# Pairwise feature interaction on 1,024 rows: two batch halves of 512 become three parts of 256, 256 and 512

**Profile.** The page is one execution under the profiler, slowest core; times in us unless marked ns, Lnnn a source line. Parts: engine busy times, 40 slices in busy tenths (PEclk is TensorE's granted clock), DMA queues, the critical chain, the costliest instruction groups (busy, mean ns, idle before and its releaser), DMA issues.

```text
span 697.3 us, 8716 instructions
## 1 busy us (share of the span) xinstructions
PE 642.2 (92%) x3472; PEld 226.3 (32%) x3472; DVE 452.5 (65%) x390; ACT 64.5 (9%) x109; POOL 303.1 (43%) x324
## 2 busy tenths in 40 slices
PE   0157999999999999999999999999999999999997
PEld 0022333333333333333333333333333333334342
DVE  0033678787888788878678788788888888860000
ACT  0111101110000010000310100100000001001111
POOL 6777777777777761430677777700000000000000
PEclk9998999999999999999999999999999999999999
DMA  7112222222222231212122232211111111000000
GB/s 248 26 28 62 64 67 65 77 71 64 82 67 83 65 82 46 72 50 61 44 70 75 65 83 65 67 57 39 57 38 58 39 58 39 20 1 0 0 1 0
DMA packets 23466, 39.33 MB, mean 56 GB/s; under 512 B 7905, under 2 KB 8033, under 8 KB 23298
## 3 DMA queue, kind: packets, MB, share of 16 engines
q1 hardware_dynamic: 13186, 28.26, 12.9%
q0 software_dynamic: 10240, 10.51, 6.9%
HBM read 38.73 MB, written 0.00 MB: 56 GB/s over the span
## 4 chain that ended last, share of the span: by engine, by line
PE 86%; POOL 9%; issue 3%; ACT 1%; DMA 1%; DVE 0%
PE prod L201 48%; PE zsum L225 25%; PE prod L255 10%; POOL raw L169 9%; PE turned L184 3%; PE prod L208 1%; ACT h L309 0%; DMA idx<-ids 0%; DMA raw<-tbl,idx 0%; DVE y L331 0%; ACT emb L283 0%; ACT diag L281 0%; ACT y L313 0%
## 5 line engine op out<-in xcount | busy, mean ns | idle before, releaser
L331 DVE TENSOR_TENSOR y<-prod,emb 128x1024 f32<-128x1024 f32 x380 | 441.4, 1218 | 163.2 <-PE prod L201 161.9
L169 POOL DMA_INDIRECT raw<-tbl,idx x320 | 302.9, 946 | 150.0 <-issue 95.5
L201 PE MATMUL prod<-emb,kw 64*128 64x512 f32 x1520 | 364.4, 612 | 0.0
L201 PEld LDWEIGHTS prod<-emb,kw 64*128 64x128 f32 x1520 | 137.0, 187 | 208.4 <-issue 115.4
L225 PE MATMUL zsum<-y,cst 128*32 128x512 f32 x1560 | 190.6, 604 | 1.4 <-DVE y L331 1.4
L225 PEld LDWEIGHTS zsum<-y,cst 128*32 128x32 f32 x1560 | 41.8, 110 | 131.7 <-issue 83.9
L184 PE MATMUL turned<-cst,raw 128*128 128x128 f32 x160 | 28.0, 301 | 48.3 <-DMA raw<-tbl,idx 46.6
L281 ACT COPY diag<-turned 64x512 f32<-64x512 f32 x40 | 23.2, 580 | 429.8 <-PE turned L184 429.8
L255 PE MATMUL prod<-z,w_sb 128*128 128x512 f32 x112 | 48.6, 594 | 0.0
L184 PEld LDWEIGHTS turned<-cst,raw 128*128 128x128 f32 x160 | 17.9, 148 | 77.7 <-issue 42.2
L255 PEld LDWEIGHTS prod<-z,w_sb 128*128 128x128 f32 x112 | 21.1, 190 | 27.5 <-issue 27.5
(11 more groups left out here) (3 smaller groups left out, 0.3 us busy)
## 6 DMA issues: line engine op xcount, KB each, us to landing
kw<-kstream SPq DMA_DIRECT2D x78, 320.0 KB
raw<-tbl,idx POOLq DMA_INDIRECT x320
w_sb<-w SPq DMA_DIRECT2D x1, 1792.0 KB
w_sb<-w SPq DMA_DIRECT2D x1, 512.0 KB
idx<-ids SPq DMA_DIRECT2D x1, 160.0 KB, 2.6
cst<-consts SPq DMA_DIRECT2D x1, 95.0 KB, 2.9
z<-dense_t SPq DMA_DIRECT2D x1, 64.0 KB
w_sb<-w SPq DMA_DIRECT2D x1, 1.0 KB
```

The source lines that it names most:

```text
L169: pool.indirect_dma_start(raw[:, slot, t, EMBED * f:EMBED * (f + 1)], None, tables[field], bass.IndirectOffsetOnAxis(ap=idx[:, TPH * h + t ...
L201: last = pe.matmul(acc[:, f, :], w[rows, :], emb[rows, h, n, :], start=True, stop=True, tile_position=(EMBED * f, 0))
L331: dve.tensor_tensor(y[:, S % Y_RING, :, :], prod[S % PRODS][:, :, :], e, ALU.mult).then_inc(y_ready, 1)
```

**Timings so far.**

| | before |
|---|---|
| median of 3 runs | 700.37 us |
| the profiled execution's own time | 699.07 us |
| its span | 697.3 us |
| TensorE matmul busy | 642.2 us (92%) |
| TensorE weight load busy | 226.3 us (32%) |
| VectorE busy | 452.5 us (65%) |
| ScalarE busy | 64.5 us (9%) |
| GpSimd busy | 303.1 us (43%) |
| moved by DMA | 39.33 MB |

**Reference program.**

```python
# 1024 rows, 40 fields, 64 values each; ids differ for every row and field
e = jnp.stack([tbl_0[ids[:, 0]], ..., tbl_39[ids[:, 39]]], axis=1)
row, col = np.triu_indices(40, k=1)
z = jnp.einsum('bpk,epk,bpe->bp', e[:, row], kernel, e[:, col])   # 780 pairs, kernel 64 x 780 x 64
h = jnp.concatenate([z, dense_ctx], axis=1)
h = jnp.maximum(h @ W_top1 + b_top1, 0.0)
h = jnp.maximum(h @ W_top2 + b_top2, 0.0)
y = h @ W_top3
```

**Modification.** The batch is swept in three parts: rows 0 to 255, 256 to 511 and 512 to 1,023. All 20 blocks and 195 steps are gone through in each part, so the weights are streamed three times. In the two narrow parts a visit of the `prod` and `y` buffers holds two neighbouring steps of the same block n where there are two, so that VectorE's instruction still has up to 1,024 elements; an odd step out and a diag step are visits of their own. Rings, lag and batches of sums now count visits. Part 2 is as wide as a half was, and the dense layers still take halves of 512.

```diff
+PARTS = [(0, 256), (256, 256), (512, 512)]
...
+def visits_of(width):
+
+    visits, s = [], 0
+    while s < NSTEPS:
+        two = (width < HALF and s + 1 < NSTEPS and STEPS[s][0] == STEPS[s + 1][0] == "full"
+               and STEPS[s][1] == STEPS[s + 1][1] and (s + 1) % (GROUP // 2))
+        visits.append([s, s + 1] if two else [s])
+        s += len(visits[-1])
+    return visits
+
+
+def batches_of(visits):
+
+    batches = []
+    for v, steps in enumerate(visits):
+        if not batches or len(batches[-1]) == BATCHED or steps[0] % (GROUP // 2) == 0:
+            batches.append([])
+        batches[-1].append(v)
+    return batches
...
+def place(part):
+
+    start, width = PARTS[part]
+    h, col = divmod(start, HALF)
+    return h, slice(col, col + width), range(start // P, (start + width) // P)
...
-            for b in range(HALVES * BLOCKS):
-                h, n = divmod(b, BLOCKS)
+            for b in range(NPARTS * BLOCKS):
+                part, n = divmod(b, BLOCKS)
...
-                for t in range(TPH):
+                for i, t in enumerate(place(part)[2]):
...
+            def product(v):
+                part, steps = VISITS[v]
+                h, cols, _ = place(part)
+                width = PARTS[part][1]
+                if v >= PRODS:
+                    pe.wait_ge(y_ready, v - PRODS + 1)
+                pe.wait_ge(emb_ready, part * BLOCKS + STEPS[steps[0]][1] + 1)
+                acc = prod[v % PRODS]
+                for k, s in enumerate(steps):
...
+                    to = slice(width * k, width * (k + 1))
+                    if kind == "full":
+                        for f in range(2):
+                            rows = slice(EMBED * f, EMBED * (f + 1))
+                            last = pe.matmul(acc[:, f, to], w[rows, :], emb[rows, h, n, cols], start=True, stop=True,
+                                             tile_position=(EMBED * f, 0))
...
+                for v in visits:
+                    for k, s in enumerate(VISITS[v][1]):
+                        for f in range(2):
+                            q = 2 * s + f
+                            c, slot = 32 * (q % 4), (q % GROUP) // 4
+                            last = pe.matmul(zsum[c:c + 32, 0:width], sel[:, SEL - 2 * slot:SEL - 2 * slot + 32],
+                                             y[:, v % Y_RING, f, width * k:width * (k + 1)], start=(slot == 0),
+                                             stop=(q + 4 >= min(NTILES, GROUP * (g + 1))), tile_position=(0, c))
...
-                dve.tensor_tensor(y[:, S % Y_RING, :, :], prod[S % PRODS][:, :, :], e, ALU.mult).then_inc(y_ready, 1)
+                dve.tensor_tensor(y[:, v % Y_RING, :, used].rearrange("p f (k c) -> p f k c", k=two),
+                                  prod[v % PRODS][:, :, used].rearrange("p f (k c) -> p f k c", k=two),
+                                  e, ALU.mult).then_inc(y_ready, 1)
```

More of the change, by code:

```diff
@@ L53, with last_batch @@
 assert NSTEPS % CHUNK == 0
-BATCHES = [list(range(s, min(s + BATCHED, NSTEPS))) for s in range(0, NSTEPS, BATCHED)]
-NBATCH = len(BATCHES)
-FIRST = [next((s for s, x in enumerate(STEPS) if x[1] == n), 0) for n in range(BLOCKS)]
+def visits_of(width):
[13 more added lines that the diff above has]
+    return batches
+VISITS, BATCHES = [], []
+for part, (_, width) in enumerate(PARTS):
+    at = len(VISITS)
+    mine = visits_of(width)
+    VISITS += [(part, steps) for steps in mine]
+    BATCHES += [[at + v for v in batch] for batch in batches_of(mine)]
+NVISITS, NBATCH = len(VISITS), len(BATCHES)
+NPARTS = len(PARTS)
+VISIT_OF = {(part, s): v for v, (part, steps) in enumerate(VISITS) for s in steps}
+BATCH_OF = {v: j for j, batch in enumerate(BATCHES) for v in batch}
+FIRST = [VISIT_OF[part, next((s for s, x in enumerate(STEPS) if x[1] == n), 0)]
+         for part in range(NPARTS) for n in range(BLOCKS)]
+DIAG_VISIT = [VISIT_OF[part, s] for part in range(NPARTS) for s, x in enumerate(STEPS) if x[0] == "diag"]
+def place(part):
+    start, width = PARTS[part]
+    h, col = divmod(start, HALF)
+    return h, slice(col, col + width), range(start // P, (start + width) // P)
 def z_row(q):
     return q // GROUP, 32 * (q % 4) + 2 * ((q % GROUP) // 4)
-def last_batch(g):
-    return min(GROUP // 2 * (g + 1), NSTEPS) // BATCHED - (0 if min(GROUP // 2 * (g + 1), NSTEPS) % BATCHED else 1)
+def last_batch(i):
+    part, g = divmod(i, GROUPS)
+    return BATCH_OF[VISIT_OF[part, min(GROUP // 2 * (g + 1), NSTEPS) - 1]]
 def build(nc, dense_t, ids, tables, w1, b1, w2, b2, w3, kstream, consts, out):
@@ L118, in build, with gathers_into @@
         h_ready = sem("h_ready")
[L120 to L128, removed]
+        def gathers_into(b):
+            return 32 * sum(len(place(i // BLOCKS)[2]) for i in range(b % RAW_RING, b + 1, RAW_RING))
         block = ctx.enter_context(nc.Block())
@@ L139, in load_weights @@
                 if c >= K_RING:
-                    sp.wait_ge(prod_ready, CHUNK * (c - K_RING + 1))
+                    part, k = divmod(c - K_RING, CHUNKS)
+                    sp.wait_ge(prod_ready, VISIT_OF[part, CHUNK * (k + 1) - 1] + 1)
                 sp.dma_start(kw[:, slot, :, :], kstream[c % CHUNKS]).then_inc(k_in[slot], 16)
@@ L151, in _ @@
             sp.dma_start(z[DENSE_ROW:P, :, GROUPS - 1, :], dense_t).then_inc(small_in, 16)
-            for c in range(K_RING, HALVES * CHUNKS):
+            for c in range(K_RING, NPARTS * CHUNKS):
                 load_weights(c)
@@ L169, in _ @@
                         pool.indirect_dma_start(
-                            raw[:, slot, t, EMBED * f:EMBED * (f + 1)], None, tables[field],
-                            bass.IndirectOffsetOnAxis(ap=idx[:, TPH * h + t, field:field + 1], axis=0),
+                            raw[:, slot, i, EMBED * f:EMBED * (f + 1)], None, tables[field],
+                            bass.IndirectOffsetOnAxis(ap=idx[:, t, field:field + 1], axis=0),
                         ).then_inc(gathered[slot], 16)
@@ L178, in turn @@
             def turn(b):
-                slot = b % RAW_RING
-                pe.wait_ge(gathered[slot], 16 * 2 * TPH * (b // RAW_RING + 1))
+                slot, tiles = b % RAW_RING, len(place(b // BLOCKS)[2])
+                pe.wait_ge(gathered[slot], gathers_into(b))
                 if b:
                     pe.wait_ge(emb_ready, b)
-                for t in range(TPH):
+                for t in range(tiles):
                     last = pe.transpose(turned[:, P * t:P * (t + 1)], raw[:, slot, t, :], ident)
@@ L185, in turn @@
                 last.then_inc(block_turned, 1)
[L187 to L209, removed]
-                last.then_inc(prod_ready, 1)
@@ L212, in sum_batch @@
[L212 to L227, removed]
+            def product(v):
[7 more added lines that the diff above has]
+                for k, s in enumerate(steps):
+                    kind, n, m = STEPS[s]
+                    c = part * CHUNKS + s // CHUNK
+                    if s % CHUNK == 0:
+                        pe.wait_ge(k_in[c % K_RING], 16 * (c // K_RING + 1))
+                    w = kw[:, c % K_RING, s % CHUNK, :]
+                    to = slice(width * k, width * (k + 1))
[4 more added lines that the diff above has]
+                                             tile_position=(EMBED * f, 0))
+                    else:
+                        for f in range(2):
+                            rows = slice(EMBED * f, EMBED * (f + 1))
+                            for r in range(2):
+                                out_rows = slice(EMBED * r, EMBED * (r + 1))
+                                last = pe.matmul(acc[out_rows, f, to], w[rows, out_rows],
+                                                 emb[rows, h, n - 3 + 2 * f + r, cols],
+                                                 start=True, stop=True, tile_position=(EMBED * f, EMBED * r))
+                last.then_inc(prod_ready, 1)
@@ new lines, in sum_batch @@
+            def sum_batch(j):
+                visits = BATCHES[j]
+                part, steps = VISITS[visits[0]]
+                width = PARTS[part][1]
+                g = 2 * steps[0] // GROUP
+                if 2 * steps[0] % GROUP == 0 and part * GROUPS + g:
+                    pe.wait_ge(z_saved, part * GROUPS + g)
+                pe.wait_ge(y_ready, visits[-1] + 1)
+                for v in visits:
+                    for k, s in enumerate(VISITS[v][1]):
+                        for f in range(2):
+                            q = 2 * s + f
[3 more added lines that the diff above has]
+                                             stop=(q + 4 >= min(NTILES, GROUP * (g + 1))), tile_position=(0, c))
@@ L228, in sum_batch @@
                 last.then_inc(batch_summed, 1)
             turns, sums = 0, 0
[L231 to L234, removed]
+            for v in range(NVISITS):
+                while turns < NPARTS * BLOCKS and FIRST[turns] - LEAD <= v:
                     turn(turns)
                     turns += 1
```

(46 more changed lines are left out.)

**Outcome.** Faster: a run takes 0.61% less time than it did.

The changed kernel takes 695.43 us (median of 4 runs, 695.25 to 696.16) against 700.07 us for the kernel before (4 runs, 698.87 to 700.43). The ratio is 0.9939 with a 95% interval of 0.9921 to 0.9956: 4.6 us faster, clear of zero. The profiled execution took 696.16 us, the slowest of the four; its span is 694.4 us.

The account below looks back on a forecast made before the run. TensorE was taken to bound the kernel almost everywhere, except at the start, where it waits for gathers. 700.4 us less 25 us gained at the start plus 13 us for narrow parts gave about 688 us, between 679 and 708.

Parts of the forecast that it names:

- the price of the narrow parts: Both narrow parts: starting costs 4 us, turns 3 us, second part boundary 3 us and single visits 3 us, 13 us added.
- TensorE bounds the kernel but for the start, which waits for gathers: Whole kernel: TensorE busy all 100 us of the steady stretch; at the start 46.6 us of idle time ended with a gather.
- Gain at the start 25 us: Start: block 7 there some 40 us sooner, less about 15 us for 22 narrow steps done instead of wide ones.
- Weight loads stay hidden behind 256 columns: Narrow parts: twice the weight loads, a pair of narrow matmuls 0.21 us, loads expected to stay hidden, if barely.
- the strongest way to a slower kernel: Narrow parts: loads not hidden, 0.26 us per pair instead of 0.21, about 39 us added, 727 us; slower overall 0.19.
- Starting costs of product runs and batches: Narrow parts: about 0.34 us per batch for a group of products and sums, some 6 more batches each, 4 us in all.
- Single visits 3 us: Narrow parts: visits that hold one step instead of two add 3 us.
- Twenty more turns: Narrow parts: 20 more turns, each with half the transposes, add 3 us.
- second part boundary 3 us: Between parts: one more boundary, with its short blocks, adds 3 us.
- Weights streamed three times are free: Whole sweep: 39 additional chunks of weights cost nothing, with DMA at a share of 0.24.
- closing layers unchanged: End of the kernel: the wide part comes last and the closing layers stay as they were, no cost given.

**Why the prediction was right in direction and too high in size.**

The prediction said 688 us, 12 us faster, within 679 to 708 us. The kernel took 695.4 us, 4.6 us faster. The main cause of the outcome: splitting the first 512 rows into two narrow parts shortens the start by 22 us, because a block of 256 rows is gathered in 5 us instead of 10 us, and costs 17 to 19 us again, because TensorE's work in narrow parts is cut into more groups. With the wide part moved first the kernel took 716.6 us beside 699.25 us for the kernel before: the cost of 17.4 us alone, without the gain. The step that failed is the price of the narrow parts: 13 us forecast, 19.3 us in the traces. Gain and cost nearly cancel, so the direction held by a narrow margin. Figures "by the account" below come from pricing every group of TensorE work in a trace by one set of prices; what is left is start and waits.

**TensorE bounds the kernel but for the start, which waits for gathers: right.** With half of the gathers of the first eight blocks left out, and all steps as wide as before, the kernel took 669.5 us, 29.8 us less. Slots, rings and lags were those of the kernel before, so they are not the reason. In the changed kernel TensorE's idle time that ended with a gather fell from 46.6 us to 26.0 us.

**Gain at the start 25 us: right, 3 us too high.** The estimate had block 7 ready 40 us sooner and took off 15 us for the steps that were only half as wide. In the traces block 7 is transposed at 47.71 us instead of 85.02 us, 37.3 us sooner: TensorE was already saturated at block 6, so block 7 had to queue. 37.3 - 15 gives 22.3 us, and by the account the start took 54.3 us before and 32.2 us now, 22.1 us less.

**Weight loads stay hidden behind 256 columns: right.** That they don't was the strongest way to a slower kernel in the prediction (727 us). A step has two pairs of product matmuls, and each further narrow step takes 0.43 us, 0.21 us for a pair; eight narrow steps in one run take 3.73 us and four wide ones 3.70 us, though the narrow run has twice the loads:

```profile
141.28 3.32 PEld L242 LDWEIGHTS prod<-emb,kw 64*128 64x128 f32 x32 [0.41 <-DVE y L372]
141.28 3.73 PE L242 MATMUL prod<-emb,kw 64*128 64x256 f32 x32
```

From the first load to the end of the last, 3.32 us, a load runs for 3.02 us, so they are just inside. The Trainium skill, "TensorE: Matmul & The Clock Gate", section "Step-by-step: what each phase is for", says that the next tile's weights load while the current matmul runs; the rows above agree.

**Starting costs of product runs and batches, 4 us for some 6 more batches in each narrow part: mis-sized.** A product run is an unbroken sequence of products of full steps, a batch the sums that are made at once. The number of batches was about right, 31 in a narrow part instead of 24.5 (half of a wide part's 49). But a product run is also ended by a block's transposes or a diag step, not only by a batch, so product runs rise from 128 to 149 and diag steps from 10 to 15. With 0.21 us for a product run, 0.17 us for a diag step and 0.145 us for a batch, the starts add 7.2 us. Changing only the batches of the narrow parts, from four visits to two, brought 50 more batches and 38 more product runs and took 707.05 us, 11.6 us more, with the same matmuls, columns and weight loads. By the account the groups took 16.8 us more there, and a shorter start and fewer waits gave 5.9 us back. The Trainium skill, "TensorEngine Tiling (Array Packing)", section "Key Properties", says that changing the tiling mode drains TensorE. Here transposes use 128x128 tiles, full products 64x128, diag steps 64x64 and sums 128x32, and every change of kind shows a start cost; no run here changes the kind of matmul without changing the tiling, so whether the drain is the reason was not tested.

**Single visits 3 us: the step that failed most, mis-sized, and VectorE was wrongly left out.** A visit holds two narrow steps, or one where there is no neighbour. Odd numbers of steps do two things that the prediction did not see. A batch of seven steps takes the 1.92 us of eight, since its last round of four tiles is half empty: 4.3 us over both parts. And product runs with a single step among pairs reach a later visit before VectorE has freed one of the three product buffers: ten waits, 2.9 us. The prediction argued from VectorE's busy share of 81%, which says nothing of three buffers and a product run of four visits. Together 7.2 us. That the parts of this sum are as the account has them rests on the traces; no run removed only the half-empty rounds or only these waits.

**Twenty more turns (a block's transposes) 3 us, second part boundary 3 us:** the first right, 3.2 us; the second mis-sized, about 1 us.

So 25 - 13 = 12 us was forecast. The traces have 22.1 us gained and 19.3 us paid (14.6 us of work and 4.7 us of waits), 2.9 us before rounding, and that is also the difference of the two profiled executions. The medians differ by 4.6 us; the executions of the kernel before spread over 1.6 us and those of the changed one over 0.9 us, and no trace explains the rest. With the wide part first the cost is 17.4 us by time and 17.6 us by trace.

**Weights streamed three times are free, closing layers unchanged: right.** DMA's share was 0.39 from 200 to 300 us, in the second narrow part, and no wait for weights shows among those of TensorE in either trace. The last part took the same in both kernels, 282.0 us before and 281.7 us now.

**What to carry to other kernels.**

Where gathers or loads feed growing work, a narrower first part brings the bound engine to saturation sooner, and the gain can be read from two numbers: when the saturating block arrives, and how much narrower work lies behind it then. Price the other side by counting groups, not instructions: halving the columns halved the time per matmul here, but all that is paid once for each product run, batch or partly filled round is paid again for half the work. And a busy share below 100% on the second engine does not clear it: look at the number of buffers and the longest stretch of work that the first engine does without a pause.

**What the hardware showed beside that.**

Early in each kernel matmuls of TensorE took up to twice their later time. In the changed kernel five steps took 4.64 us at 25.84 us and 2.43 us at 176.03 us; in the kernel before one wide step took 2.08 us at 35.97 us against 1.13 us later, and four took 5.15 us at 45.98 us against 3.70 us:

```profile
35.97 2.08 PE L201 MATMUL prod<-emb,kw 64*128 64x512 f32 x4
45.98 5.15 PE L201 MATMUL prod<-emb,kw 64*128 64x512 f32 x16
```

TensorE had been idle for most of the time ahead of them. The granted clock does not show it at first; in the changed kernel (PE, PEld, DVE, ACT, POOL busy us and instructions, granted clock, DMA share, GB/s):

```profile
20.00:30.00 10.00, 5.47 (x24) 3.81 (x24) 1.87 (x2) 1.37 (x4) 7.56 (x9) 1.00 0.12 26
30.00:40.00 10.00, 7.17 (x49) 3.34 (x48) 3.79 (x5) 1.48 (x4) 7.55 (x9) 0.73 0.22 59
40.00:50.00 10.00, 10.00 (x94) 6.63 (x88) 6.09 (x6) 1.37 (x4) 7.56 (x8) 0.93 0.34 94
```

The granted clock reads 1.00 from 20 to 30 us and 0.73 and 0.93 in the next two windows. The factor fits the two levels of 1.2 and 2.4 GHz; why the first window reads 1.00 stayed open. Both kernels have such a stretch, and it counts as part of the start. It explains little of the gain: of the 22.1 us won at the start, 20.6 us are idle time that ended with a gather (46.6 us less 26.0 us).
